# A 128x1 GpSimd memset, waited for, ahead of every lot of four row gathers in a graph-attention kernel

## The edit

In `again`, which issues the gathers of every chunk but the first two of a stage, GpSimd now fills a column `pad` of one float in each partition and waits for that fill, behind the wait for `summed` and ahead of the four gathers. Nothing reads `pad`. `REST = 1` makes that every lot; a new semaphore `paused` counts the fills.

```diff
-    HELD = 4
-    assert tiles % T == 0 and N % 2 == 1 and H % 4 == 0 and T % BANKS == 0 and LOTS % RING == 0 and LOTS % HELD == 0
+    HELD, REST = 4, 1
+    assert LOTS % REST == 0 and tiles % T == 0 and N % 2 == 1 and H % 4 == 0 and T % BANKS == 0 and LOTS % RING == 0 and LOTS % HELD == 0
...
+        pad = c.sb("pad", [P, 1])
...
+        paused = c.sem("paused")
...
+                def pause(n):
+                    nc.gpsimd.memset(pad[:, :], 0.0).then_inc(paused, 1)
+                    pool.wait_ge(paused, n)
+
                 def again(i, r):
                     pool.wait_ge(src_in[r], i * 16 + 32)
                     for q in range(LOTS):
                         pool.wait_ge(summed, i * (2 * T) + r * T + (q + 1) * LOT + RING * LOT)
                         pool.sem_inc(passed, 1)
+                        if q % REST == 0:
+                            pause(((2 * i + r) * LOTS + q) // REST + 1)
                         for u in range(LOT):
                             gather(r, q * LOT + u)
```

## What the kernel has to compute

```python
# h: (nodes, heads, head_dim), e = leaky_relu(a_src[src] + a_dst[dst])
m = jax.ops.segment_max(e, dst, num_segments=N)
e = jnp.exp(e - m[dst])
denom = jax.ops.segment_sum(e, dst, num_segments=N)
alpha = e / denom[dst]
msg = alpha[:, :, None] * h[src]
out = jax.ops.segment_sum(msg, dst, num_segments=N)
```

## The kernel as it stood

| | |
|---|---|
| time, median of 3 | 9545.61 us (9542.24 to 9546.25) |
| profiled execution, its time / its span | 9543.25 us / 9541.5 us |
| PE, DVE, ACT, POOL busy | 7083.1 (74%), 6169.4 (65%), 3421.9 (36%), 5239.6 (55%) us |
| first message stage, gathers issued | 607.4 to 2865.0 us |
| second message stage, gathers issued | 5229.5 to 7518.2 us |
| mean granted clock of TensorE | 0.86 |

### Profiler output for the unedited kernel

How to read it: one execution, slowest core, us unless ns; L and a number is a source line. 1 busy time by engine, 2 the same in 40 slices (tenths; PEclk the granted TensorE clock), 3 DMA queues, 4 the chain that set the end, 5 groups by cost and what they waited for, 6 DMA issues and landing times. The chain is left out here.

```text
span 9541.5 us, 84666 instructions
## 1 busy us (share of the span) xinstructions
PE 7083.1 (74%) x22541; PEld 4086.0 (43%) x22541; DVE 6169.4 (65%) x17557; ACT 3421.9 (36%) x7448; POOL 5239.6 (55%) x5326
## 2 busy tenths in 40 slices
PE   0536666666568999999997576777677549999985
PEld 0422222222234555555556233333333246666655
DVE  7967777777776545555545688888888863333335
ACT  0313434434343333333334333434343453333324
POOL 0137777777771110010433777777777576777753
PEclk9768888788889999999998777777777759999997
DMA  3246666666661000000215666666667542222229
GB/s 102 74 136 214 214 216 218 213 214 215 215 218 62 27 27 20 25 27 27 28 23 141 201 219 213 216 219 216 215 218 220 182 132 61 68 69 66 66 73 315
DMA packets 665409, 1341.19 MB, mean 141 GB/s; under 512 B 202523, under 2 KB 401278, under 8 KB 664034
## 3 DMA queue, kind: packets, MB, share of 16 engines
q0 software_dynamic: 238688, 579.40, 23.5%
q1 hardware_dynamic: 399616, 730.71, 22.3%
q10 hardware_dynamic: 26626, 25.65, 0.8%
HBM read 711.27 MB, written 636.81 MB: 141 GB/s over the span
## 5 line engine op out<-in xcount | busy, mean ns | idle before, releaser
L1249 POOL DMA_INDIRECT g_acc<-htab,g1sm_src x1760 | 1753.5, 996 | 545.8 <-issue 492.9
L1249 POOL DMA_INDIRECT g_acc<-htab,g0sm_src x1760 | 1722.4, 979 | 589.1 <-issue 498.9
L1356 PE MATMUL g1sm_sump<-g_acc,g1sm_to 128*128 128x264 f32 x3520 | 1510.8, 534 | 412.6 <-DVE g_acc L1502 332.1
L1356 PE MATMUL g0sm_sump<-g_acc,g0sm_to 128*128 128x260 f32 x3520 | 1346.2, 480 | 354.1 <-DVE g_acc L1502 267.3
L1502 DVE TENSOR_TENSOR g_acc<-g_acc 128x256 f32<-128x256 f32 x3520 | 1462.8, 416 | 99.0 <-ACT g_acc L1287 31.1
L802 POOL DMA_INDIRECT re_rerows<-rtab,re_resrc x1024 | 991.8, 969 | 370.4 <-issue 296.6
L1356 PEld LDWEIGHTS g1sm_sump<-g_acc,g1sm_to 128*128 128x128 f32 x3520 | 662.1, 235 | 1217.8 <-DVE g_acc L1502 841.8
L1356 PEld LDWEIGHTS g0sm_sump<-g_acc,g0sm_to 128*128 128x128 f32 x3520 | 596.1, 212 | 1071.8 <-DVE g_acc L1502 726.3
L2383 DVE SCALAR_TENSOR_TENSOR g_acc<-f_yp,f_wgt,g_acc 128x256 f32<-128x256 f32 x784 | 342.6, 479 | 952.1 <-PE f_yp L2303 948.0
L2171 POOL DMA_DIRECT2D x<-g_acc x25 | 20.0, 801 | 1551.8 <-DVEq L2392 1399.2
L1525 DVE SCALAR_TENSOR_TENSOR g_acc<-g_acc,g1sm_side,g1sm_sump 128x264 f32<-128x264 f32 x1705 | 819.3, 481 | 0.2
(11 more groups left out here) (453 smaller groups left out, 9376.2 us busy)
## 6 DMA issues: line engine op xcount, KB each, us to landing
sums<-g_acc SPq DMA_DIRECT2D x440, 528.0 KB, 3.7
sums<-g_acc SPq DMA_DIRECT2D x440, 520.0 KB, 3.6
z<-k_arena SPq DMA_DIRECT2D x96, 512.0 KB
k_arena<-z SPq DMA_DIRECT2D x33, 1024.0 KB, 14.2
g_acc<-htab,g0sm_src POOLq DMA_INDIRECT x1760
g_acc<-htab,g1sm_src POOLq DMA_INDIRECT x1760
x<-g_acc POOLq DMA_DIRECT2D x48, 512.0 KB, 3.4
re_rerows<-rtab,re_resrc POOLq DMA_INDIRECT x1024
```

Source lines behind the costliest of these rows:

```text
L1249: nc.gpsimd.indirect_dma_start(slot[a][:, u, :], None, table, bass.IndirectOffsetOnAxis(ap=src[a][:, u:u + 1], axis=0)).then_inc(landed[a] ...
L1356: nc.tensor.matmul(sump[u % BANKS][:, 0:W], to[u // LOT % RING][:, u % LOT, :], slot[a][:, u, 0:W], start=True, stop=True).then_inc(summed, 1)
```

## On the chip

The edit hardly moved the run time (+0.50%).

The kernel with the pauses takes 9593.04 us (median of 8 runs, 9586.83 to 9596.52) against 9545.67 us before (median of 8): 47.4 us more, a ratio of 1.0050 with a 95% interval of 1.0039 to 1.0061. The profiled execution took 9589.22 us, its span is 9587.3 us.

The account below looks back on a forecast made before the run. The prediction took GpSimd's stream of gathers to set the pace in both message stages. It added 848 pauses x 0.32 us = 271 us to 9545.6 us, giving about 9820 us, range 9660 to 9980 us.

Parts of the forecast that it names:

- GpSimd sets the pace in the message stages: Both message stages: consumers have slack behind GpSimd, one gather every 1.28 us, so a pause's added time reaches the end in full.
- The number, 848 pauses: Both message stages: 53 chunks x 8 lots x 2 stages = 848 added pauses, none in each stage's first two chunks.
- The price, 0.32 us a pause: GpSimd ahead of each lot: memset plus unknown gap, 0.10 to 0.40 us, taken as 0.32 us, 271 us in all.
- the one for shorter gathers: Both message stages: a calmer stream shortens mean gathers of 979 and 996 ns towards 949 ns; half of that, about 70 us.
- the low end of the bracket: GpSimd's pauses: almost no gap between gather and memset, 0.10 us each, 85 us over 848.
- The heavier case: Gathers behind pauses last 1.57 instead of 0.95 us, as behind an iota; 0.6 us more each, about 10,330 us.
- The way to the other side: Message stages: memset and wait vanish inside 0.30 us of issue and gathers shorten, about 70 us, 9475 us; faster 0.04.
- The argument that the median of 949 ns already stands at the floor: Message-stage gathers: little chance of shortening, since their 949 ns median already stands at the floor of 942 ns.

## Looking back

### Why the forecast of 9820 us was right in its direction and wrong in its size

**The main cause.** The change costs 47 us (9545.67 to 9593.04 us) because GpSimd waits for its own fill. With the wait taken away and all 848 fills left in, the kernel took 9536.14 us against 9534.70 us for the kernel before on the same chip (ratio 1.0002, 0.9993 to 1.0011). A gather has 0.30 us of idle engine ahead of it anyway, and a fill of 0.11 us fits in there. Only where the engine must also see the fill finished does the next gather start 0.27 us behind the fill instead of 0.19 us: 0.08 us a pause by these rows, 0.09 us by the stage sums, about 76 us for 848. Of these, 25 us came back in the second stage, where the gathers became shorter on average (996 to 982 ns), and 2 us were added in the first (979 to 980 ns). That leaves 53 us; the two stages grew by 51 us.

**GpSimd sets the pace in the message stages, and the price of a pause reaches the end in full: right.** Four times as many pauses, one ahead of each gather, cost 265 us; the stages' lengths answer to the sums of fills, gaps and gathers on GpSimd to within 2 us in the change.

**The number, 848 pauses: right.** The trace has 424 fills in each stage.

**The price, 0.32 us a pause, 271 us in all: wrong, and this is the step that failed.** It added to the 0.10 us of fill an unknown gap from the end of a gather to the fill, of nothing to 0.30 us, and took about 0.22 us for it. The traces show no gap there at all. The gap behind the fill was taken to stay at 0.30 us, or to be 0.10 us longer; it is a little shorter, 0.27 us. So the price is 0.12 + 0.27 - 0.30 = 0.09 us, three and a half times less, and the sum would have been 848 x 0.09 = 76 us. The second term that was off is the one for shorter gathers, left out of the sum; it is worth 23 us. The measured 9593 us lie below the range of 9660 to 9980 us; the low end of the bracket, with 848 x 0.10 = 85 us, would have given 9631 us. The trace of before had a hint. GpSimd's small fills and iotas followed one another without a gap, in the records even overlapping a little:

```profile
1.02 0.10 POOL L97 MEMSET k_low<- 128x1 f32 x1
1.05 0.10 POOL L98 MEMSET k_eps<- 128x1 f32 x1
...
2925.27 0.13 POOL L496 IOTA g_rowno<- 128x1 int32 x1 [4.70 <-DMA g_acc<-sums,k_lasts]
2925.35 0.21 POOL L497 IOTA g_target<- 128x98 int32 x1
```

A gap of 0.30 us for which no late data or semaphore accounts stood only ahead of transfers, be they behind another transfer or behind an addition of the engine. A gap that belongs to the start of a transfer is not paid a second time ahead of a fill put before it. No row had a fill directly behind a transfer, so this was a hint and no proof; I used the middle of an open bracket where the pattern of gaps pointed to its low end.

The Trainium skill, GPSIMD Engine Reference, section Instruction dispatch, says that the completion of an instruction gates what waits for its semaphore and does not hold back the engine's next instruction. The traces agree: 0.19 us behind the fill without a wait, 0.27 us with it.

**The heavier case, in which a gather behind such an instruction lasts 1.57 us: wrong.** The 848 gathers behind a fill and its wait have a median of 0.95 us like the others, and means of 980 and 958 ns in the two stages, against 980 and 982 ns for all.

**The way to the other side, in which the pause vanishes inside the 0.30 us and the gathers get shorter: it held in part, and had a chance of 4%.** The fill does vanish there, the wait does not. The second stage's gathers lost 24.9 us together and the first stage's gained 1.8 us, together a third of the 70 us that this way expected. The argument that the median of 949 ns already stands at the floor was a poor one: the median said nothing of the mean, whose excess over it is made almost wholly by the 23% (first stage) and 34% (second stage) of the gathers that last over 1.00 us.

**Where the long gathers come from.** With the message multiplication reading a factor of one from PSUM instead of its weight from SBUF, and no pauses, the mean gather fell from 979 to 948 ns and from 996 to 960 ns, and the kernel took 9424.91 us against 9536.04 us. So most of the excess comes from the multiplication's second SBUF input, when the multiplication begins just ahead of the gather: in the second stage 230 gathers with one beginning within 0.15 us ahead of to 0.05 us behind their start lasted 1.12 us on average before, and 295 such gathers lasted 0.95 us with the factor in PSUM. The gather itself reads its row numbers from SBUF. The Trainium skill, SBUF — State Buffer, section Who interferes with whom, states that a VectorE instruction with two SBUF inputs contends with a GpSimd instruction that reads SBUF; the traces agree, with 1.16 us for a gather that began 0.04 us behind such a multiplication and 0.95 us for one that began 0.09 us ahead of it. With that collision out of the way in both kernels, the gathers gave back 7 us instead of 23, and the pauses cost 61 us instead of 47; the difference of these two times is within their intervals, that of the gathers is read from the traces.

**Why the first stage's gathers did not get shorter.** In both stages fewer gathers meet the multiplication: those with one beginning from 0.25 us ahead to 0.05 us behind their start went from 422 to 232 in the first stage and from 517 to 375 in the second. But in the first, 54 gathers now begin during a step of the score arithmetic that reads both its inputs from SBUF, where 1 did before, and last 1.21 us on average. Another 54, beside a pair of scans, went from 0.97 to 1.16 us. That takes back what the others gave. That these steps lengthen a gather is read from the times at which they run; no run took them away.

**What stays open.** Whether fewer collisions must follow from a pause. With a pause ahead of the third gather of each lot instead of the first, the mean gathers were 970 and 983 ns; with one ahead of each gather, 968 and 979 ns; with the change, 980 and 982 ns. In the second stage the gathers that meet the multiplication were 469, 267 and 375 in these three, so it matters where the pauses lie, and the nearly equal means there can be chance. By what rule the moments fall, and whether the slower stream counts too, was not separated; without the wait the means were 976 and 994 ns, nearly those of before.

### What to carry to other kernels

Before pricing an instruction put into a tight stream, look at what the engine's idle gaps stand ahead of: if they belong to the start of the neighbour, a short instruction hides in them and only a wait for its result shows, here 0 against 0.09 us each. A wait that is long met costs nothing (the wait for `summed` left the gap at 0.30 us in the kernel before); a wait for the instruction just issued cost 0.08 us here. And where the mean of an instruction that sets the pace stands above its median, find what it collides with: taking the second SBUF input away from another engine's multiplication was worth 111 us in a run that left the weights out, more than twice what the change cost.

### What the runs showed of the hardware that was not expected

- A 128x1 fill on GpSimd starts within about 0.01 us of the end of a gather and takes 0.118 us (median of 848); the idle 0.30 us stands ahead of the gather and shrinks to 0.19 us behind a fill that is not waited for.
- GpSimd's wait for its own fill moves the next gather from 0.19 to 0.27 us behind the fill.
- In the second stage of the kernel before, a gather of 128 rows lasted 1.12 us on average when VectorE began a 128x256 multiplication with two SBUF inputs within 0.15 us ahead of to 0.05 us behind its start, and 0.95 us when one began 0.05 to 0.25 us behind it. With one of the two inputs in PSUM it lasted 0.95 us at either moment.
- The multiplication is not held up in turn: those that began while a gather ran took 0.42 us, as did the others.
